# Attention units of a fused two-layer kernel: the first weights half of the next unit ahead of the scores, ScalarE's maskings ahead of the second exponential, the second value product behind the projection

## The edit

In every unit but 0 and 9 the first weights half (and its exponential on ScalarE) is done in the unit before: on TensorE after the first value product and ahead of the scores, on ScalarE after the second exponential. ScalarE's masked queries now come ahead of the second exponential, and the copy of the next window ahead of the heads' copy. TensorE's second value product of the unit before now comes behind the projection. The order in which PSUM buffers are handed out follows.

```diff
+APART = (0, MIDDLE + 1)
 ...
@@ plan_section (order of the PSUM rings)
                 for u in range(UNITS):
-                    job("st", 2 * u, act_exp, 2 * u + 1)
-                    if u not in (0, MIDDLE + 1):
-                        weigh(u - 1, 1)
+                    if u in APART:
+                        job("st", 2 * u, act_exp, 2 * u + 1)
                     if layer0:
                         input0(INPUT_AT[u])
                     if u + 2 < UNITS:
                         job("qkv", u + 2, dve_v, u + 3)
+                    if u not in (0, MIDDLE + 1):
+                        weigh(u - 1, 1)
 ...
                     weigh(u, 0)
+                    if u + 1 < UNITS and u + 1 not in APART:
+                        job("st", 2 * u + 2, act_exp, 2 * u + 3)
                     if u + 2 < UNITS:
                         scores(u + 2)
@@ TensorE
                     for u in range(UNITS):
-                        eng.wait_ge(act_mt.sem, act_mt.now(i, u + 1))
-                        weights(u, 0)
-                        if u not in (0, MIDDLE + 1):
-                            weigh(u - 1, 1)
+                        if u in APART:
+                            eng.wait_ge(act_mt.sem, act_mt.now(i, u + 1))
+                            weights(u, 0)
                         if layer0:
                             input0(INPUT_AT[u])
                         if u + 2 < UNITS:
                             project(u + 2, i, 0)
+                        if u not in (0, MIDDLE + 1):
+                            weigh(u - 1, 1)
                         if u + 2 < UNITS:
                             maxima(u + 1, i, 0)
                         weights(u, 1)
 ...
                         weigh(u, 0)
+                        if u + 1 < UNITS and u + 1 not in APART:
+                            eng.wait_ge(act_mt.sem, act_mt.now(i, u + 2))
+                            weights(u + 1, 0)
                         if u + 2 < UNITS:
                             scores(u + 2, i, 0)
@@ ScalarE
-                        exponentials(u, 0)
+                        if u in APART:
+                            exponentials(u, 0)
 ...
                             keys(u + 2, i, 0)
-                        exponentials(u, 1)
                         if u + 2 < UNITS:
                             queries(u + 2, i)
+                        exponentials(u, 1)
                         if u + 2 == UNITS:
                             maxima(u + 1, i, 0)
                         if layer0:
                             input0(INPUT_LATE_AT[u])
+                        if u + 1 < UNITS and u + 1 not in APART:
+                            exponentials(u + 1, 0)
+                        if u + 3 < UNITS and u != MIDDLE:
+                            window(u + 3, i, 0)
                         if u not in (0, MIDDLE + 1):
                             attended(u - 1)
-                        if u + 3 < UNITS and u != MIDDLE:
-                            window(u + 3, i, 0)
```

## The program it belongs to

```python
x = x + conv3x3(quantise(min(1, abs(gn(x)))), sign(W) * mean(abs(W))) + b      # layer 0
h = gn(x)                                                                       # layer 1
x1 = window_attention(h[..., :32])  # 8 x 8 windows, 4 heads of 8 channels, softmax(q k^T + pos) v
x2 = abs(irfft2(change_amplitude_and_phase(rfft2(h[..., 32:]))))
x = x + concat([x1, x2]) @ proj_w.T + proj_b
```

## Where the time went without the edit

| | before |
|---|---|
| time, median of 3 runs | 11301.54 us |
| profiled execution: its own time / its span | 11315.43 us / 11313.6 us |
| busy: PE / PEld / DVE / ACT / POOL | 84% / 66% / 70% / 61% / 28% |
| mean granted TensorE clock | 0.93 |
| chain that ended last, by engine | PE 39%, issue 24%, DVE 17%, ACT 13%, POOL 3% |
| TensorE idle just before the scores (L683), whole run | 954.3 us, of it 603.6 us ended by ScalarE's queries (L985), 263 times |

### Profiler output for the unedited kernel

One profiled execution on the slowest core, in us unless ns is written; L12 is line 12 of the kernel. 1 busy time (PEld: TensorE's weight loads), 2 busy tenths in 40 slices (PEclk: granted clock), 3 DMA queues, 4 the chain that ended last, 5 costly groups with the idle time before them and its releaser, 6 DMA issues.

```text
span 11313.6 us, 235949 instructions
## 1 busy us (share of the span) xinstructions
PE 9555.3 (84%) x92418; PEld 7521.2 (66%) x92418; DVE 7893.6 (70%) x12876; ACT 6936.6 (61%) x10049; POOL 3134.5 (28%) x1743
## 2 busy tenths in 40 slices
PE   5888888888888888888888888888888888888887
PEld 4666666666666666666666666666666666666666
DVE  5677676776766767767767677676676766766765
ACT  4566665666665666666666566665666665666655
POOL 1223232232222322223223233232232322322223
PEclk8999999999999999999999999999999999999998
DMA  2101111011111111110111101111011111111100
GB/s 43 37 21 24 37 38 36 22 23 37 38 37 26 19 37 38 37 31 15 36 37 37 37 18 27 37 38 37 22 23 37 38 37 26 18 37 38 37 22 22
DMA packets 1695814, 354.98 MB, mean 31 GB/s; under 512 B 1626000, under 2 KB 1629072, under 8 KB 1694608
## 3 DMA queue, kind: packets, MB, share of 16 engines
q1 hardware_dynamic: 1620880, 204.08, 10.5%
q10 hardware_dynamic: 73728, 134.25, 3.2%
HBM read 136.80 MB, written 134.22 MB: 24 GB/s over the span
## 4 chain that ended last, share of the span: by engine, by line
PE 39%; issue 24%; DVE 17%; ACT 13%; POOL 3%; SPq 2%; DMA 1%; ACTq 1%; DVEq 0%; POOLq 0%
PE large L735 11%; PE large L815 4%; PE large L579 4%; PE large L683 3%; PE small L707 3%; PE large L663 2%; POOL pr L1514 2%; PE large L667 2%; ACT ks L973 2%; ACT pr L1031 2%; ACT qm L985 2%; DVE planes L1293 2%; PE large L744 2%; PE large L727 2%; DVE qm L1325 2%
## 5 line engine op out<-in xcount | busy, mean ns | idle before, releaser
L1514 POOL TENSOR_TENSOR pr<-pr 128x1024 bf16<-128x1024 f32 x1024 | 1983.1, 1937 | 3983.8 <-ACT pr L1031 3961.2
L735 PE MATMUL large<-qm,ks 128*128 128x256 f32 x8192 | 2408.4, 446 | 91.6 <-issue 85.7
L735 PEld LDWEIGHTS large<-qm,ks 128*128 128x128 f32 x8192 | 1777.4, 228 | 374.6 <-issue 108.7
L1031 ACT ACTIVATE pr<-large 128x1024 f32<-128x1024 f32 x1024 | 1050.7, 1026 | 1128.4 <-PE large L744 1111.6
L683 PE MATMUL large<-ks,qm 128*128 128x128 bf16 x8192 | 695.1, 249 | 954.3 <-ACT qm L985 603.6
L1298 DVE TENSOR_REDUCE mx<-large 128x16 f32<-128x1024 f32 x1024 | 1206.3, 1220 | 266.5 <-PE large L683 254.7
L1325 DVE TENSOR_SCALAR qm<-large,q_scale,q_bias 64x512 f32<-64x512 f32 x1024 | 775.7, 795 | 706.1 <-PE large L744 621.8
L1521 POOL TENSOR_TENSOR planes<-planes 128x260 f32<-128x260 f32 x256 | 207.7, 811 | 3803.7 <-ACT planes L914 3803.7
L683 PEld LDWEIGHTS large<-ks,qm 128*128 128x128 bf16 x8192 | 600.2, 111 | 984.4 <-issue 983.5
L579 PE MATMUL large<-qp,conv_w 128*128 128x512 bf16 x4608 | 1045.5, 381 | 14.7 <-DVE qp L1215 14.7
L707 PE MATMUL small<-vt,pr 128*128 128x34 bf16 x32768 | 986.3, 178 | 36.5 <-POOL pr L1514 35.9
(11 more groups left out here) (142 smaller groups left out, 18696.7 us busy)
## 6 DMA issues: line engine op xcount, KB each, us to landing
gfo<-x SPq DMA_DIRECT2D x512, 256.0 KB, 3.4
out<-planes ACTq DMA_DIRECT2D x512, 256.0 KB, 2.2
vt<-vs SPq DMA_DIRECT2D x2048, 32.0 KB, 2.9
qm<-pos_t SPq DMA_DIRECT2D x16, 64.0 KB
ks<-c_eye SPq DMA_DIRECT2D x16, 32.0 KB
xt<-L_conv_W SPq DMA_DIRECT2D x2, 144.0 KB
inv_h<-c_inv_h SPq DMA_DIRECT2D x1, 128.0 KB
w_p<-proj_t SPq DMA_DIRECT2D x8, 2.0 KB
```

Source lines behind the costliest of these rows:

```text
L735: nc.tensor.matmul(p[:, a * 256:(a + 1) * 256], ks[:, u % 2, 4 * s + a, :], qm[:, u % 2, 4 * s + a, :], start=a % 2 == 0, stop=False, skip ...
L1031: act(pr[:, s, :, :], slots.get("st", 2 * u + s)[:, :].rearrange("p (a n) -> p a n", a=4), ACT.Exp)\
L1514: eng.tensor_tensor(w.bitcast(bf16)[:, 0::2], w, w.bitcast(bf16)[:, 1::2], ALU.subtract)\
```

## A guess before measuring

TensorE was taken as full in convolution units but idle before the scores in about seven others per image. A quarter of the 986 us ceiling, about 245 us, off the kernel before gave 11060 us, range 10870 to 11260 us.

## Timing with the edit

The edit saved 0.83% of the run time.

The changed kernel took 11203.82 us (median of 4 runs, 11195.97 to 11238.94), the kernel before 11302.91 us on the same chip: 99 us less, a ratio of 0.9917 with a 95% interval from 0.9893 to 0.9941. The forecast was 11060 us, 10870 to 11260 us: the time lies in the range, but less than half of the forecast gain came.

What follows compares the result with a forecast made beforehand.

Steps and rivals of the forecast that it cites:

- both losses: Unit without convolution: TensorE idle 2.71 us before the scores, next weights half 1.69 us slower; about 4.4 us, should largely go.
- a quarter of a ceiling of 986 us: About seven units in each of 32 images lose 4.4 us; about 245 us gained, as ScalarE and VectorE fill several units.
- one small new wait: Projection takes the first weights half's PSUM buffer and waits for its 1.02 us exponential, covered only by the 1.11 us scores.
- the convolution units give and take nothing: Units with a convolution: the change neither gains nor loses time there.
- in a convolution unit TensorE runs back to back: Convolution unit, 13.15 us from one first weights half to the next: TensorE always busy, so no order shortens it.
- strongest way to a slower kernel: Waiting for the exponential costs some 13 units 0.5 us each, 208 us more, 11510 us; slower by over 0.2%: chance 0.11.

## Review

### Why the prediction was only partly right

The kernel became 99 us faster where 241 us were forecast (11060 us). The main cause of the measured gain is that ScalarE's masked queries come ahead of the second exponential: with that part alone, on the kernel before, the time fell by 299 us, to 10994.7 us. In a unit without convolution the gap before the scores fell by it from 2.71 to 1.65 us, and 5.7 of the 9.7 us that an image gained came in two stretches with a convolution. The other parts of the change, on top of this one, gave 209 us of it back, through waits that the prediction did not see. (The whole change without this part was not run.)

- The prediction held that TensorE loses 2.71 us before the scores and again in the slow weights half behind that gap (3.63 us), and that both losses largely go where nothing else binds. This mechanism was right. TensorE's idle time before the scores fell from 954 to 137 us, though 167 us of waiting for VectorE now stand before the weights; in the stretch up to unit 3 the half took 1.97 us, and the stretch fell from 13.69 to 11.06 us.
- It expected a quarter of a ceiling of 986 us, 245 us. The quarter was a judgement, worked out from no row. The six stretches up to units 1, 3, 4, 5, 7 and 9 won 8.04 us an image, times 32 images 257 us; but they are picked here for having gained, so that this is near 245 us is luck. As the size of the whole it failed, because it left out what follows.
- It expected one small new wait, of the projection for the exponential. That was the only new wait that it named, and it is small: 29 us of idle TensorE before the projection in the whole run. **This is the step that failed: the waits that counted were others.** The second value product, moved behind the projection, also releases SyncE's placing of v, and the next image's input loads stand behind that on SyncE. TensorE waited 4.97 us for the input ahead of unit 2's second weights half. With the loads put first on SyncE the changed kernel took 11050.1 us, 154 us less. And the next unit's exponential on ScalarE stands ahead of the heads' copy, which frees the PSUM buffer of the second value product. With the copy first in units 10 to 15 it took 11069.7 us, 134 us less. With both mended it took 10897.4 us, 306 us less: these two orders took more than the 209 us by which the change fell short of its best part.
- It held that the convolution units give and take nothing. They did both. The stretches up to units 10 and 14 won 5.44 us an image, because GpSimd's operation behind the later exponential no longer holds up VectorE's (read from the traces; no run isolates it). Those up to 11, 12, 13 and 15 lost 4.83 us, of it 3.09 us up to unit 15 by the wait for the heads' copy. The net is near zero only because the two cancel.
- It held that in a convolution unit TensorE runs back to back, so that no order makes it shorter. That was read from two units. It holds for units 11 and 12 (13.15 us before, 13.49 after), but before the change the stretches up to units 10, 13 and 14 took 15 to 18 us, with 2.0 to 3.4 us of idle TensorE before the scores.
- Its strongest way to a slower kernel, 0.5 us of waiting for the exponential in every unit, did not come: units 11 and 12 lost 0.34 us each, and TensorE stood idle in them for 0.1 us.

What stays open: the 2.74 us an image lost up to units 6 and 8. With the value product put back ahead of the projection these two stretches took 27.56 us, as before the change, so its move is what costs there; by which step is not shown. In the traces TensorE waits 3.64 us up to unit 8 for VectorE's normalising (L1349), and up to unit 6 2.39 us for VectorE's row maxima (L1309) and 1.28 us for the normalising. Over the whole run the wait for the normalising, just before the heads' transpose, grew from 87.6 to 372.3 us by the change, and it is 458.3 us in the kernel told next: in both it is TensorE's largest wait for a single cause. In no experiment was it taken away by itself.

The value product behind the projection was not needed. With it undone and the heads' copy first in every unit the kernel took 10788.9 us, the lowest here: a ratio to before of 0.955. (The heads' copy first in every unit with the value product behind the projection was not run.)

### What to carry to other kernels

When an operation moves on one engine, list what it releases: every queue that waits for it holds up all that stands behind that wait, here the input loads behind the placing of v, and every buffer that it or its readers free. Read the gap from several units, not from the cleanest pair, since units that look alike by their code had different waits. Try the parts of a reorder one by one: one line of it was worth 299 us and the whole of it 99.

### What the runs showed of the hardware

GpSimd's operations hold up some of VectorE's. VectorE's 128x260 operation with two SBUF operands (L1248, in the changed kernel L1259) took 0.43 us alone and 2.04 us where it started 0.13 us behind GpSimd's 1.90 us subtraction; it ended 0.27 us behind it. Over the whole run of the kernel before and of the changed one (groups by line, VectorE):

```profile
L1248 DVE TENSOR_TENSOR planes<-planes 128x260 f32<-128x260 f32 x256 | 160.5, 627 | 8.7
```

```profile
L1259 DVE TENSOR_TENSOR planes<-planes 128x260 f32<-128x260 f32 x256 | 113.7, 444 | 8.7
```

Same work, 47 us less. An operation with a single SBUF operand met the same in unit 13 of the kernel before: 2.28 us against 0.70. VectorE's reciprocal (L1250), also with one, took 1.77 us with the subtraction beside it and 1.76 us without. The Trainium skill's page "SBUF — State Buffer", section "SBUF: two separate sides", says that the two engines share a pair of ports as an exclusive lock held for a whole instruction, for VectorE operations with two SBUF inputs or in a 2-port mode; the trace agrees with it in these durations.

The weights half took 1.97 us behind a gap of 1.81 us, but 3.75 us behind one of 3.06 us. In the stretches by engine of the changed kernel the granted clock was 0.50 (1.2 GHz) in the second and 1.00 (2.4 GHz) in a half that stood behind no gap:

```profile
3876.80:3880.40 3.60, 3.60 (x8) 0.50 0.01 2
3892.90:3894.80 1.90, 1.90 (x13) 1.00 0.00 0
```

The columns are the stretch, its length, TensorE's busy time and matmuls, the granted clock, and the DMA's share and GB/s. So behind the gap of 3.06 us the half took 1.78 us more. The length of the last gap alone does not tell which it will be: with ScalarE's queries ahead of the second exponential as the only change, a half took 3.76 us, at a granted clock of 0.50, where TensorE had been idle for 1.65 us, had run the scores for 1.08 us and had been idle again for 0.68 us.
